# Where the start's constants are loaded, and which engine fills the border rows, in a four-sample attention and convolution kernel

### Which function is being tuned?

```python
def reference(x, ...):
    x = x + window_attention(group_norm(x), qkv_w, qkv_b, proj_w, proj_b, rpb_table)  # roll by 4, bias + mask, softmax
    return x + dynamic_conv(group_norm(x), w1, bn_gamma, bn_beta, bn_mean, bn_var, w2, b2, bias)

def dynamic_conv(x, w1, ..., w2, b2, bias):
    y = relu(batch_norm(x.mean(axis=(2, 3)) @ w1.T))          # 24 values a sample
    w = (y @ w2.T + b2).reshape(b, c, 7, 7)                   # 7x7 taps per sample and channel
    return depthwise_conv(x, w, pad=3) + bias[None, :, None, None]
```

### What does the change do?

Eleven constants stay first on ScalarE's queue. The other eight, the reads of `rel` and the zeroing of `toep` go to SyncE's queue behind sample 0 and its slabs. VectorE scales the biases after the statistics, no longer between them. GpSimd fills the border rows (by an addition of a zero column) ahead of its last multiplication in the passage, VectorE's column pads wait for that multiplication, the values product comes ahead of the transposes, ScalarE issues half of the second lot of taps, and there are fewer fillers before the convolution and more in the start.

```diff
-WARM_NEXT = 4
-WARM_START = 34
+WARM_NEXT = 0
+WARM_START = 38
...
-        CONST_DMAS = 19
+        CONST_DMAS, REST_DMAS = 11, 8
...
             for r in range(2):
                 load_slab(0, r, r)
+
+            def rest(dst, src):
+                sp.dma_start(dst, src).then_inc(s_rest, 16)
+
+            for a, t in enumerate((bn_gamma, bn_beta, bn_mean, bn_var)):
+                rest(bnp[:, a, :], t.partition_broadcast(C))
+            rest(tokm[:], tok_mask)
+            rest(w1s[:], w1T)
+            rest(b2s[:], b2.rearrange("(c t) -> c t", c=C))
+            rest(cb[:], cbias.rearrange("(c o) -> c o", o=1))
+            sp.wait_ge(s_rel, 16 * WS)
+            for w in range(2):
+                for yq in range(WS):
+                    src = rel[:, :, WS - 1 - yq:2 * WS - 1 - yq, :].rearrange("x h r k -> x h (r k)")
+                    q0 = N * w + WS * yq
+                    sp.dma_start(s[0][q0:q0 + WS, 0:HEADS, :], src).then_inc(s_bias, 16)
+            sp.wait_ge(s_cleared, 2)
+            sp.dma_start(toep.rearrange("c k a t -> (c k a t)").rearrange("(p n) -> p n", p=P),
+                         area[:, 4 * GN:4 * GN + TOEP // P]).then_inc(s_zero, 16)
...
-                    load_taps(sp, n, range(WS))
+                    load_taps(sp, n, range(WS // 2 if n == 1 else WS))
...
+            def full_rows(b):
+
+                pool.wait_ge(s_mrow, b + 1)
+                pool.wait_ge(s_by, 32 * ROWS * (b + 1))
+                for i, (part, by) in enumerate(((slice(0, BLK), 0), (slice(P - BLK, P), BY - 1))):
+                    wait_past(pool, s_rows, 2 * b + i)
+                    nc.gpsimd.tensor_tensor(x1[part, by, :, 1:BX],
+                                            mrow[part, 2, :].unsqueeze(2).broadcast_to([BLK, C, BX - 1]),
+                                            zcol[part, 0:1].unsqueeze(2).broadcast_to([BLK, C, BX - 1]),
+                                            ALU.add).then_inc(s_rows, 1)
...
                 mult(2, n + 2)
                 sub_max(3, n + 3)
+                pool.wait_ge(s_sub, n + 4)
+                full_rows(b - 1)
+                pool.wait_ge(s_rows, 2 * b)
                 mult(3, n + 3)
...
                 act.wait_ge(s_toep[0], 16 * b)
                 load_taps(act, 0, range(WS // 2, WS))
+                evac_v(ua + 2, 0)
                 evac_pt(2 * ua + 3)
-                evac_v(ua + 2, 0)
                 evac_ot(ua + 1, 1)
-                full_rows(b - 1)
...
-            def full_rows(b):
-                for part, by in ends:
-                    pad = nc.scalar.activation(x1[part, by, :, 1:BX],
-                                               mrow[part, 2, :].unsqueeze(2).broadcast_to([BLK, C, BX - 1]), ACT.Copy)
-                pad.then_inc(s_rowfull, 1)
...
+                act.wait_ge(s_toep[1], 16 * (b + 1))
+                load_taps(act, 1, range(WS // 2, WS))
...
             const(idn[:], ident)
+            const(wp[0:C, :], proj_wT)
+            const(pbrow[:], proj_b.partition_broadcast(P))
+            assert n == CONST_DMAS
             act.dma_start(s[1][:, 0:4, :], a_mask.rearrange("v p k -> p v k")).then_inc(s_bias, 16)
             span = 2 * WS - 1
             for xq in range(WS):
                 src = bass.AP(rpb_revT.tensor, WS - 1 - xq, [[span, HEADS * span], [1, WS]])
                 act.dma_start(rel[xq].rearrange("h r k -> (h r) k"), src).then_inc(s_rel, 16)
-            const(wp[0:C, :], proj_wT)
-            const(pbrow[:], proj_b.partition_broadcast(P))
-            for a, t in enumerate((bn_gamma, bn_beta, bn_mean, bn_var)):
-                const(bnp[:, a, :], t.partition_broadcast(C))
-            const(tokm[:], tok_mask)
-            const(w1s[:], w1T)
-            const(b2s[:], b2.rearrange("(c t) -> c t", c=C))
-            const(cb[:], cbias.rearrange("(c o) -> c o", o=1))
-            assert n == CONST_DMAS
-            act.wait_ge(s_rel, 16 * WS)
-            for w in range(2):
-                for yq in range(WS):
-                    src = rel[:, :, WS - 1 - yq:2 * WS - 1 - yq, :].rearrange("x h r k -> x h (r k)")
-                    q0 = N * w + WS * yq
-                    act.dma_start(s[0][q0:q0 + WS, 0:HEADS, :], src).then_inc(s_bias, 16)
-            act.wait_ge(s_cleared, 2)
-            act.dma_start(toep.rearrange("c k a t -> (c k a t)").rearrange("(p n) -> p n", p=P),
-                          area[:, 4 * GN:4 * GN + TOEP // P]).then_inc(s_zero, 16)
+            gn_square(0)
+            gn_sqrt(0)
             act.wait_ge(s_sqv, 1)
             nc.scalar.activation(bns[:, 0, :], bns[:, 0, :], ACT.Sqrt).then_inc(s_sqs, 1)
-            gn_square(0)
-            gn_sqrt(0)
             act.wait_ge(s_cleared, 3)
+            act.wait_ge(s_qkbias, 3)
             for i in range(2):
                 evac_q(i, i, ps_qk)
...
-                    tt(qkb[:, j:j + 1], qkm[:, j:j + 1], qkvb[:, min(j, 1):min(j, 1) + 1], ALU.mult)
+                    tt(qkb[:, j:j + 1], qkm[:, j:j + 1], qkvb[:, min(j, 1):min(j, 1) + 1], ALU.mult).then_inc(s_qkbias, 1)
+                dve.wait_ge(s_rest, 16 * REST_DMAS)
...
                     invert(3, n + 3)
+                    dve.wait_ge(s_p, n + 4)
                 dve.wait_ge(s_mrow, b + 1)
...
-                if i == CHUNKS // 2:
-                    set_up_norms()
...
             gn_hand_over(0)
+            set_up_norms()
...
-                warm_up(3)
+                warm_up(2)
                 hidden(b - 1)
                 transpose(2, n + 2, 0)
                 pe.wait_ge(s_y, ua)
...
                 attend(0, n + 2, ua + 1, 1)
                 warm_up(3)
                 keys(ua + 3, 1, 3)
-                transpose(3, n + 3, 2)
+                pe.wait_ge(s_pt, n + 3)
+                warm_up(1)
                 pe.wait_ge(s_qk, 2 * (ua + 4))
                 val(ua + 2, 2)
+                transpose(3, n + 3, 0)
...
-                pe.wait_ge(s_rowfull, b + 1)
+                pe.wait_ge(s_rows, 2 * (b + 1))
```

More of the change, by code:

```diff
@@ L120, in conv_preact_kernel @@
         passed = sb("passed", [P, 1])
+        zcol = sb("zcol", [P, 1])
         bnst = sb("bnst", [C, CHUNKS, 6])
@@ L168, in conv_preact_kernel @@
         s_onesrow = sem("ones_row_set")
+        s_qkbias = sem("qk_bias_ready")
+        s_rest = sem("late_constants_loaded")
         s_pass = sem("slab_waited")
+        s_rows = sem("border_rows_filled")
         s_setup = sem("setup_step")
@@ L172, in conv_preact_kernel @@
             ("gn_step", "gn_grouped", "gn_var", "gn_sqrt", "gn_ready")]
-        s_gnst, s_gnsqd, s_rowfull, s_bnst, s_yrmm, s_yrow = [sem(n) for n in
-            ("gn_moments", "gn_means_squared", "rows_filled", "chunk_moments", "yrow_multiplied", "yrow_ready")]
+        s_gnst, s_gnsqd, s_bnst, s_yrmm, s_yrow = [sem(n) for n in
+            ("gn_moments", "gn_means_squared", "chunk_moments", "yrow_multiplied", "yrow_ready")]
         s_xn, s_qkmm, s_qk, s_vmm, s_v = [sem(n) for n in
@@ L374, in _ @@
                 nc.gpsimd.memset(v[i][:], 0.0)
+            nc.gpsimd.memset(zcol[:], 0.0)
             nc.gpsimd.memset(kcol[:], 0.0).then_inc(s_cleared, 1)
+            pool.wait_ge(s_cleared, 3)
             def sub_max(i, n):
@@ L450, in sample @@
                     next_groups(b + 1)
+                else:
+                    full_rows(b)
             pool.wait_ge(s_gnok, 1)
@@ L617, in sample @@
                     pads(b)
-                    full_rows(b)
                     act.wait_ge(s_toep[0], 16 * (b + 1))
```

### Where does the old version spend its time?

How to read it: one execution, slowest core, us unless ns; L and a number is a source line. 1 busy time by engine, 2 the same in 40 slices (tenths; PEclk the granted TensorE clock), 3 DMA queues, 4 the chain that set the end, 5 groups by cost and what they waited for, 6 DMA issues and landing times.

```text
span 1518.1 us, 52338 instructions
## 1 busy us (share of the span) xinstructions
PE 1413.6 (93%) x21474; PEld 908.3 (60%) x21474; DVE 1200.7 (79%) x2047; ACT 1089.4 (72%) x1864; POOL 892.2 (59%) x842
## 2 busy tenths in 40 slices
PE   8489999999989999999998999999998999999796
PEld 3156666665676666666565666665566666666465
DVE  2569999988658999988755999998865888888644
ACT  0258888888458888888545888888745888888434
POOL 1258888876207787777202878887610888888200
PEclk9589999999999999999998999999999999999898
DMA  9112323322564222212545223331256211121355
GB/s 221 36 33 66 80 79 88 98 51 49 128 175 119 81 74 79 76 49 55 117 114 171 71 79 86 98 81 45 59 126 184 78 43 43 43 58 44 69 122 175
DMA packets 95208, 134.44 MB, mean 89 GB/s; under 512 B 18808, under 2 KB 68184, under 8 KB 94168
## 3 DMA queue, kind: packets, MB, share of 16 engines
q1 hardware_dynamic: 85696, 128.52, 32.6%
q10 hardware_dynamic: 9368, 3.95, 1.1%
HBM read 78.02 MB, written 27.70 MB: 70 GB/s over the span
## 4 chain that ended last, share of the span: by engine, by line
PE 76%; DVE 6%; issue 5%; ACTq 3%; ACT 3%; SPq 2%; DMA 2%; POOL 2%; DVEq 0%; POOLq 0%
PE ps_t L1070 12%; PE ps_s L1057 9%; PE ps_o L1083 8%; PE ps_vy L1036 8%; PE ps_qk L1040 8%; PE ps_qk L1046 7%; PE ps_vy L1089 7%; PE ps_t L1234 4%; SPq L272 2%; PE ps_qk L1234 2%; PE ps_vy L1095 2%; PE ps_o L1234 2%; PE ps_t L1252 2%; PE ps_t L1101 2%; ACTq L661 1%
## 5 line engine op out<-in xcount | busy, mean ns | idle before, releaser
L379 POOL TENSOR_TENSOR area<-area,mx 128x768 f32<-128x768 f32 x256 | 376.8, 1472 | 284.4 <-DVE mx L798 283.9
L384 POOL TENSOR_TENSOR area<-area,rc 128x768 f32<-128x768 f32 x256 | 383.9, 1500 | 97.4 <-DVE rc L806 97.1
L793 DVE TENSOR_TENSOR area<-ps_s,bias 128x768 f32<-128x768 f32 x256 | 243.6, 951 | 101.4 <-PE ps_s L1057 99.1
L505 ACT ACTIVATE area<-ps_t 128x768 f32<-128x768 f32 x256 | 207.3, 810 | 149.5 <-PE ps_t L1070 138.1
L798 DVE TENSOR_REDUCE mx<-area 128x12 f32<-128x768 f32 x256 | 243.8, 952 | 8.6
L1083 PEld LDWEIGHTS ps_o<-area,v 128*32 128x32 f32 x6144 | 126.2, 111 | 195.5 <-issue 194.0
L802 DVE TENSOR_REDUCE sm<-area 128x12 f32<-128x768 f32 x256 | 241.5, 943 | 1.8 <-ACT area L501 1.3
L1070 PE MATMUL ps_t<-idn,area 128*128 128x128 f32 x1536 | 226.1, 284 | 16.3 <-POOL area L384 7.4
L501 ACT ACTIVATE area<-area 128x768 f32<-128x768 f32 x256 | 213.5, 834 | 3.6 <-POOL area L379 3.4
L486 ACT ACTIVATE kk<-ps_qk,qkb,qkm 96x512 f32<-96x512 f32 x256 | 184.3, 768 | 25.6 <-PE ps_qk L1040 14.7
L1070 PEld LDWEIGHTS ps_t<-idn,area 128*128 128x128 f32 x1536 | 166.4, 142 | 46.5 <-issue 16.6
(11 more groups left out here) (153 smaller groups left out, 1804.3 us busy)
## 6 DMA issues: line engine op xcount, KB each, us to landing
x<-x SPq DMA_DIRECT2D x64, 408.0 KB, 5.2
out<-x SPq DMA_DIRECT2D x60, 384.0 KB, 4.9
slab<-in_x SPq DMA_DIRECT2D x32, 576.0 KB, 6.8
chunk<-in_x SPq DMA_DIRECT2D x96, 192.0 KB, 2.4
area<-toep SPq DMA_DIRECT2D x96, 128.0 KB, 3.3
slab<-toep SPq DMA_DIRECT2D x80, 128.0 KB, 3.4
x<-in_x SPq DMA_DIRECT2D x8, 768.0 KB, 15.3
slab<-in_x SPq DMA_DIRECT2D x32, 192.0 KB, 6.3
```

Source lines behind the costliest of these rows:

```text
L379: nc.gpsimd.tensor_tensor(s[i % 4], s[i % 4], mx[i % 4][:].unsqueeze(2).broadcast_to([P, GH, N]), ALU.subtract).then_inc(s_sub, 1)
L384: nc.gpsimd.tensor_tensor(s[i % 4], s[i % 4], rc[i % 4][:].unsqueeze(2).broadcast_to([P, GH, N]), ALU.mult).then_inc(s_p, 1)
L793: tt(s[i % 4].rearrange("p (e j a) k -> p e j (a k)", e=2, a=2), ps_s[:, :, 0:2 * P].rearrange("p j (e n) -> p e j n", e=2), term, ALU.add ...
```

### How long did it take before?

| | |
|---|---|
| time, median of 3 | 1522.87 us (1522.6 to 1525.09) |
| profiled execution, its time and span | 1519.87 us, 1518.1 us |
| busy: TensorE, VectorE, ScalarE, GpSimd | 93%, 79%, 72%, 59% |
| mean granted TensorE clock | 0.965 |
| GpSimd subtract and multiply, 768 elements a partition | 1.47 and 1.50 us |
| start: the last 15 chunks of sample 0's statistics | 39.24 to 48.2 us |
| start: VectorE begins on an eighth of sample 0 (8 loads) | at 6.38, 9.72, 12.91, 16.09 and 19.62 us |
| start: the four sums that make the attention bias | 2.10 us |
| first passage: the filter's copy for DRAM | at 374.22 us, 0.62 us |
| first passage: first convolution product | at 388.28 us |

### What was predicted before the run?

TensorE (93% busy) was taken to set most of the pace, the change acting where it waits. Sum: 1522.9 - 15 (start) + 3 (three passages) + 3 (last sample), a little back from the clock: 1513 us, range 1503 to 1521.

### Did it help?

The kernel now needs 0.71% less time.

| | before | after |
|---|---|---|
| time, median of 9 runs each | 1522.4 us (1514.32 to 1525.09) | 1509.51 us (1503.27 to 1516.16) |
| ratio | | 0.9929, 95% interval 0.9905 to 0.9952 |
| span of the profiled execution | 1518.1 us | 1510.1 us |
| mean granted TensorE clock | 0.965 | 0.963 |
| busy VectorE, GpSimd | 1200.7, 892.2 us | 1214.0, 904.1 us |

The ratio is not the quotient of the medians, which lie 12.9 us apart: it says 10.8 us less. The two traces, one execution each, differ by 8.0 us. They can be cut at the same instructions: the first bias addition, the sums over a sample that open the passage (`yst`, VectorE), the end of the filter's copy for DRAM, the first product of the convolution and the first transpose behind it.

A forecast was written before the change was run, and what follows sets the result against it.

The forecast's parts named there:

- this gain: Start, up to the first bias addition: it comes at about 53 us instead of 68.26, a gain of 15 us.
- the bias table as the new gate: Start: with ScalarE's queue free near 33 to 35 us, the bias table's reads on SyncE set the first addition.
- the term: Start: the 15 us taken off the time for the earlier first bias addition, at about 53 us.
- Its own terms for the table: Start: 16 issues from about 37 us end near 48 us, plus 2 us to land and 2.1 us of sums.
- the longer run of fillers costs nothing: Start: TensorE's filler products run up to 37 us and cost no time.
- GpSimd's border rows make the filter late: Passages: border rows take GpSimd about 5.5 us, filter some 3.5 us later, convolution starting near 388.5 us as before (388.3).
- The passages: Attention into convolution: 0 to +2 us at each of three, +3 in all, and +3 us in the last sample.
- The step that missed: Start: a little time back from TensorE's clock, taking the sum to 1513 us; no separate size given.
- The rival that fewer fillers make it slower: Passages: late filter and missing fillers cost 5 us each, convolution at lower clock, start gives 12: 1526 us; slower 0.06.

### Why was the prediction right?

The forecast was 1513 us for 1522.9, faster; measured were 1509.51 us and a ratio of 0.9929, which is 10.8 us less.

**Main cause: the start, for 14.1 us.** The first addition of the attention bias, the first step that needs everything the start prepares, moved from 68.26 to 54.17 us. With the start's part of the change alone the kernel took 1508.93 us, ratio 0.9914; with all the other parts alone 1521.96 us, ratio 1.0012. By the ratios that is 13.1 us less and 1.8 us more, 11.3 us together, for the 10.8 of the whole change. Two gates stood side by side and opened at nearly the same time. ScalarE issued transfers, the 16 reads of the attention bias last but one, until 48.9 us before it could square the means, and VectorE stood still for 18.63 us in the middle of its statistics for a constant and ended them at 48.2 us. Freeing VectorE alone left the first addition at 68.25 us (1519.95 us, ratio 1.0003); freeing the queue but leaving VectorE's wait between the statistics left it at 64.80 us (1520.87 us, ratio 1.0014). Freed alone, one gate gives nothing and the other 3.5 of the 14.1 us.

The forecast put this gain at 15 us, with the bias table as the new gate and the addition at about 53 us. The table is the gate, but only by 0.5 us: it is complete at 54.13 us and the scores at 53.59. Its reads began at 39.59 us and not at 37, because the stores in front of them landed 5 us after the last was issued (34.56 us). By an estimate from these times, the table read from 37 us on would have been complete at 51.5 us, and the addition would still have waited for the scores and come near 53.7 us. So of the 0.9 us by which the term was too large about half is the table. The rest is the path through the scores, 14.1 us from the hand-over of the finished statistics (39.50 us), which the forecast did not price. Its own terms for the table, 48 + 2 + 2.1, add up to 52.1 us and not to 53. That the longer run of fillers costs nothing was right: they end at 36.64 us, the first product that counts waits for VectorE until 37.12 us.

**GpSimd's border rows make the filter late, as forecast.** The change moved the filling of the image's border rows from ScalarE to GpSimd, beside VectorE's making of the filter. The forecast: 5.5 us of GpSimd, the filter 3.5 us later, the first product where it was. Measured, from the sums over a sample that the filter is made of: 5.24 us, the filter 3.5 to 3.9 us later (14.65, 14.90, 14.67 and 12.86 us after the sums, for 10.92, 11.02, 11.02 and 9.39), the convolution's first product at 24.1 us behind the sums for 24.4 in the mean of the three passages into a next sample. Beside GpSimd's operations VectorE's addition of 49 elements took 2.28 us instead of 0.21 and its copy 2.52 instead of 0.62. Two tensor-by-scalar operations that ran beside GpSimd's second kept their 0.30 and 0.15 us, and a reduction under way when GpSimd began kept its 1.38 us (at most 0.56 us of it beside GpSimd in the changed kernel). With the rows back on ScalarE both were short again and the filter was done 10.7 us after the sums (9.3 in the last sample). The Trainium skill ("SBUF — State Buffer", section "Who interferes with whom") has VectorE and GpSimd hold a shared pair of ports by an exclusive lock for a whole instruction, for VectorE with two SBUF inputs or in its two-port modes, and says that the order of issue decides who blocks. The traces agree, the last point too: where the addition started 0.04 us ahead of GpSimd it took 0.21 us, where GpSimd was 0.59 us ahead it took 2.05.

**The passages cost what the forecast said, in sum and by the traces.** These are the stretches between a sample's attention and its convolution. It said 0 to 2 us for each of three and 3 us in the last sample. From the sums to the output's transposes the four took 2.35, -0.45, 1.21 and 3.02 us more, which is 3.1 us in the first three (two of them a little outside the 0 to 2) and 3.0 in the last. The price in the last sample is the late filter: done 3.5 us later, with the first product 3.6 us later. In the first three the first product came 1.0 us earlier in all, since ScalarE's border rows and four fillers were gone (products whose result nothing uses, there to keep the clock up), 2.0 us of which had been on the path in the first passage. The convolution behind it took 4.1 us longer in all. All this is one execution of each kernel. Of all kernels traced, three had the passages as before and spent 288.99, 289.96 and 287.51 us in them, three had them as changed and spent 295.12, 292.34 and 292.68: 4.6 us more in the mean (293.4 for 288.8). The measured time of the passages' part alone allows -2 to +6 us.

**The step that missed is the one on the clock.** The forecast took "a little back from the clock in the start". Nothing came: from the hand-over of the statistics to the end of the first scores there were 14.01 us before (54.09 to 68.10) and 14.09 after (39.50 to 53.59), with the queries' products at 2.02 us a pair as before and a granted clock of 0.5 (0.61 from 40 to 42 us in the changed kernel). It weighed 1 us in a sum that otherwise gives 1513.9.

**The rival that fewer fillers make it slower falls.** It charged 5 us a passage to the late filter and the missing fillers. The clock did drop (0.82 over the first convolution's first 12 us, for 1.00) and the first convolution took 2.7 us longer, the next two 1.3 and 0.1. But with the fillers put back into the changed kernel it took 1522.59 us, 13 us more: in the first passage they ran at a granted clock of 0.69 and took 5.37 us, 5.0 of them where nothing else was waited for, and they gave back 1.5 us at most.

**What the times don't settle.** Whether the change would be better with its border rows on ScalarE. The traces say 6.4 us in the passages, the times 2.4 us (1507.07 in 4 runs, 1509.51 in 9), and single executions of the changed kernel lie 13 us apart. The gain of the filter is also not the gain of the passage: it is 4.0 us early, the first product 1.6, since it then waits 2.49 us for ScalarE's rows.

### What carries over to other kernels?

An engine that issues transfers is not free until the last one is issued: put the issues that nothing waits for on a queue whose engine has no work, and check the in-order waits of each engine on the same path, since of two gates that end together neither shows its full gain until both are gone. Before moving an elementwise operation to GpSimd, list VectorE's operations with two SBUF operands, and its copies, that run at that time: if they are the critical chain, each can wait for a whole GpSimd operation. Fillers for the clock belong into waits that exist anyway; where the wait has gone, they are the wait.

### What did the runs show of the hardware?

Small transfers behind large ones hold their issuing engine and land late. While sample 0 came in on SyncE's queue and the core moved 221 GB/s, the identity matrix on ScalarE's queue took 30.3 us from issue to landing (30.1 in the changed kernel), and the 8 stores of 2.8 KB kept that queue for 22.26 us. In the changed kernel the single constants on SyncE's queue took up to 6.77 us to issue (`w1s`, at 17.02 us). The projection weights (`wp`, 36 KB), issued at 32.08 us behind the loads, landed in 4.6 us before; issued at 5.66 us among them, they took 30.3 us. The Trainium skill ("DMA: Bandwidth & Descriptors", section "Issuing engines are not separate DMA queues") says that transfers of all issuing engines run on the same 16 DMA engines and interleave, and that spreading them over engines saves only the sequencer's time, "usually small relative to the DMA itself". The first half agrees with the late landings. The second half is where this case is unusual, and the measurement decides: ScalarE's time for issuing, 11.02 us for 16 reads of 12 KB each, was on the path.

A pair of column pads (1536 elements a partition, two SBUF operands, strided) took 5.67 us undisturbed, and 6.88 us with one 1.47 us GpSimd operation between its two instructions: the multiplication waited for the first and the second for the multiplication. Where GpSimd's second border-row operation came up beside such pads and had to wait for both, the two border-row operations took 11.04 us for 5.24.
